# Loads of attention's weights moved from ScalarE's queue to SyncE's, and the combine's layer norm taken tile by tile

**Profile.** One profiled execution on the slowest core, in us unless ns is written; L12 is line 12 of the kernel. 1 busy time (PEld: TensorE's weight loads), 2 busy tenths in 40 slices (PEclk: granted clock), 3 DMA queues, 4 the chain that ended last, 5 costly groups with the idle time before them and its releaser, 6 DMA issues. The chain is left out here.

```text
span 1903.8 us, 28904 instructions
## 1 busy us (share of the span) xinstructions
PE 1689.7 (89%) x10260; PEld 836.9 (44%) x10261; DVE 1080.3 (57%) x2353; ACT 695.7 (37%) x1412; POOL 458.9 (24%) x523
## 2 busy tenths in 40 slices
PE   5488778769999925999999999999879999999999
PEld 2334334336666612444444444444444444444444
DVE  6857677422222236878888887777574334334332
ACT  4323232213222314766666666666341111111000
POOL 3000000257777723323323422222100000000000
PEclk8589899879999968999999999999989999999999
DMA  6232633155555443000000100000030101000001
GB/s 193 80 119 96 194 116 119 67 184 170 176 168 172 162 168 125 12 1 23 23 2 12 34 1 1 1 2 1 3 131 22 45 1 45 23 1 1 1 33 57
DMA packets 68427, 132.61 MB, mean 70 GB/s; under 512 B 15185, under 2 KB 25809, under 8 KB 66769
## 3 DMA queue, kind: packets, MB, share of 16 engines
q1 hardware_dynamic: 52976, 80.12, 12.5%
q0 software_dynamic: 11616, 43.52, 7.0%
q10 hardware_dynamic: 3712, 7.34, 1.1%
HBM read 88.75 MB, written 42.21 MB: 69 GB/s over the span
## 5 line engine op out<-in xcount | busy, mean ns | idle before, releaser
L1892 POOL TENSOR_SCALAR p<-p,rinv 128x512 f32<-128x512 f32 x256 | 184.3, 732 | 431.8 <-DVE rinv L2105 431.8
L2035 ACT ACTIVATE p<-psS,nmx 128x512 f32<-128x512 f32 x256 | 173.5, 682 | 137.1 <-DVE nmx L2109 137.0
L2114 DVE TENSOR_TENSOR pT<-psT,pT 128x512 f16<-128x512 f32 x256 | 174.5, 682 | 49.6 <-ACT pT L2028 49.5
L1595 ACT ACTIVATE f_silu<-f_psG 128x512 f32<-128x512 f32 x64 | 38.2, 597 | 397.0 <-PE f_psU L155 397.0
L2028 ACT ACTIVATE pT<-psT 128x512 f16<-128x512 f32 x256 | 138.9, 595 | 82.4 <-PE psT L1935 79.7
L1644 DVE SCALAR_TENSOR_TENSOR f_silu<-f_psU,f_silu 128x512 f32<-128x512 f32 x64 | 44.2, 691 | 217.5 <-ACT f_silu L1595 217.5
L2109 DVE TENSOR_REDUCE nmx<-psS 128x1 f32<-128x512 f32 x256 | 163.7, 680 | 3.9 <-PE psS L1921 1.9
L1908 PE MATMUL psQK<-xT_later,wqc 128*128 128x512 f16 x384 | 96.5, 389 | 15.1 <-DVE K L2090 15.1
L1935 PE MATMUL psT<-ident,p 64*128 64x64 f32 x2048 | 91.5, 229 | 17.3 <-DVE pT L2114 17.2
L1921 PE MATMUL psS<-K,Q 64*128 64x512 f16 x768 | 105.8, 381 | 1.0 <-ACT p L2035 1.0
L153 PE MATMUL f_psG<-xT_later,f_w 128*128 128x512 f16 x256 | 97.7, 382 | 9.0 <-DVE xT_later L133 9.0
(11 more groups left out here) (312 smaller groups left out, 3582.7 us busy)
## 6 DMA issues: line engine op xcount, KB each, us to landing
e_raw<-in_w_e POOLq DMA_DIRECT2D x19, 768.0 KB, 4.9
f_raw<-in_w SPq DMA_DIRECT2D x12, 1024.0 KB, 4.8
expert_inputs<-zeros SPq DMA_DIRECT2D x8, 1280.0 KB, 6.1
e_x<-expert_inputs SPq DMA_DIRECT2D x39, 256.0 KB, 2.8
expert_outputs<-e_y SPq DMA_DIRECT2D x39, 256.0 KB, 2.1
x<-in_x SPq DMA_DIRECT2D x4, 1024.0 KB, 6.0
r_wo<-in_woT SPq DMA_DIRECT2D x16, 256.0 KB, 3.6
r_wq<-in_wq SPq DMA_DIRECT2D x16, 256.0 KB, 3.5
```

Source lines behind the costliest of these rows:

```text
L1892: nc.gpsimd.tensor_scalar(p32[n % 2][h][:, :], p32[n % 2][h][:, :], rinv[:, n % 2, h:h + 1], 1.0, ALU.mult, ALU.mult).then_inc(s_norm, 1)
L2035: nc.scalar.activation(p32[i][h][:, :], psS[h][:, :], ACT.Exp, bias=nmx[:, i, h:h + 1], accum_out=rsum[:, i, h:h + 1]).then_inc(s_exp, 1)
L2114: nc.vector.tensor_tensor(half_of(n, part, 1), turned_half(part), half_of(n, part, 0), ALU.subtract).then_inc(s_tlo, 1)
```

**Old kernel.**

| what | value |
|---|---|
| time before, median of 3 runs | 1910.81 us (1908.67 to 1918.25) |
| the profiled execution, its own time | 1905.57 us |
| its span in the trace | 1903.8 us |
| PE, DVE, ACT, POOL busy | 89%, 57%, 37%, 24% |
| granted TensorE clock at 704 to 705 us, at 719 to 721 us, at 723 to 725 us | 1.00, 0.50, 1.00 |
| PE busy at 706 to 719 us | 0.00 of 13.00 us |
| DMA share at 684 to 688 us, at 706 to 719 us | 1.01, 1.01 |

**Task.**

```python
    y = jnp.einsum('ned,ne->nd', expert_out, expert_mask)      # layer 0, two experts a token
    y = y + hs @ sw2.T
    ...
    x = x + _L0_ffn_ref(_layernorm(x, axis=-1), ...)
    x = x + _L1_xattn_ref(_layernorm(x, axis=-1), ctx_512, ...)

    # inside _L1_xattn_ref
    q_hk = (hidden_q @ Wq.T).reshape(b, s, H, K)
    q_big = jnp.einsum('bshk,hkq->bshq', q_hk, w_kc_q)
    q_r = jnp.einsum('bshq,hqr->bhsr', q_big, W_qr)
    k_r = jnp.einsum('bld,hdr->bhlr', kv_rope, W_kr)
    attn = jax.nn.softmax(jnp.einsum('bhsr,bhlr->bhsl', q_r, k_r), axis=-1)
    ctx_c = jnp.einsum('bhsl,bld->bhsd', attn, kv_rope)
    ctx_lat = jnp.einsum('bhsd,hkd->bshk', ctx_c, w_kc_kv)
    out = ctx_lat.reshape(b, s, H * K) @ Wo.T
```

**Modification.**

`wqc` of the head pairs 2 to 7 is issued by SyncE in the combine's block, behind what it already loads there, and its semaphore becomes a part of `keep`; the loads of `wvo` and of the six later `kvs` are issued by SyncE in the attention's block; ScalarE issues no loads there any more. The combine's layer norm, until now by operation over four tiles, goes tile by tile: add, statistics, root, normalise, and the low half of the tile before.

```diff
@@ def attention(self, sc):
+        self.s_wqc = sc.sem("wqc_back")
@@ def stage_combine(nc, keep, scratch):
-        ln = LayerNorm(sc, keep, "ln2", xn, ps_T)
+        st, mv = sc.sb("ln2_stats", [P, NT, 6]), sc.sb("ln2_meanvar", [P, NT, 2])
+        std, rstd = sc.sb("ln2_std", [P, NT]), sc.sb("ln2_rstd", [P, NT])
+        s_var, s_std, s_xn, s_xt, s_hi = (sc.sem("ln2_" + n) for n in ("var", "std", "xn", "transposed", "hi"))
@@ sync
             wqc_back(sp, keep, scratch, 0, 2, s_w)
+            wqc_back(sp, keep, scratch, 2, H // 2, keep.s_wqc)
             sp.wait_ge(s_w, 64)
@@ scalar
-            ln.root(nc, a, 0, 0)
-            ln.highs(nc, a, 0)
+            for n in range(NT + 1):
+                if n < NT:
+                    a.wait_ge(s_var, n + 1)
+                    nc.scalar.activation(std[:, n:n + 1], mv[:, n, 1:2], ACT.Sqrt, bias=keep.eps[:, 0:1]).then_inc(s_std, 1)
+                if n > 0:
+                    a.wait_ge(s_xt, n)
+                    nc.scalar.activation(keep.xT[:, 0, :, 0, (n - 1) * P:n * P],
+                                         ps_T[n - 1][:, :].rearrange("p (k t) -> p k t", k=KD), ACT.Copy).then_inc(s_hi, 1)
@@ vector
+            def lower(n):
+                v.wait_ge(s_hi, n + 1)
+                nc.vector.tensor_tensor(keep.xT[:, 0, :, 1, n * P:(n + 1) * P],
+                                        ps_T[n][:, :].rearrange("p (k t) -> p k t", k=KD),
+                                        keep.xT[:, 0, :, 0, n * P:(n + 1) * P], ALU.subtract)
+
             for n in range(NT):
                 v.wait_ge(s_y[n], 32)
                 xs = keep.x[:, n, :]
                 for c in range(2):
                     nc.vector.scalar_tensor_tensor(xs, y[n][c][:, :], keep.gates[:, c, n:n + 1], xs, ALU.mult, ALU.add)
                     v.drain()
-            ln.stats(nc, v, 0)
-            ln.rows(nc, v, 0)
-            ln.lows(nc, v, 0)
+                nc.vector.bn_stats(st[:, n, :], xs)
+                v.drain()
+                nc.vector.bn_aggr(mv[:, n, :], st[:, n, :]).then_inc(s_var, 1)
+                v.wait_ge(s_std, n + 1)
+                nc.vector.reciprocal(rstd[:, n:n + 1], std[:, n:n + 1])
+                v.drain()
+                nc.vector.tensor_scalar(xn[n][:, :], xs, mv[:, n, 0:1], rstd[:, n:n + 1], ALU.subtract,
+                                        ALU.mult).then_inc(s_xn, 1)
+                if n > 0:
+                    lower(n - 1)
+            lower(NT - 1)
@@ tensor
-            ln.transposes(nc, pe, 0)
+            for n in range(NT):
+                pe.wait_ge(s_xn, n + 1)
+                for k in range(KD):
+                    last = nc.tensor.transpose(ps_T[n][:, k * P:(k + 1) * P], xn[n][:, k * P:(k + 1) * P], keep.ident[:, :])
+                last.then_inc(s_xt, 1)
@@ def stage_attention(nc, keep, scratch):
-        s_wqc, s_wvo, s_kvs = sc.sem("wqc_back"), sc.sem("wvo_back"), sc.sem("kvs_back")
+        s_wqc, s_wvo, s_kvs = keep.s_wqc, sc.sem("wvo_back"), sc.sem("kvs_back")
...
+        @block.sync
+        def _(sp):
+            sp.dma_start(keep.wvo[:, :, :, :].rearrange("p h l n -> p h (l n)"),
+                         scratch.wvo[:, :, :].rearrange("h p n -> p h n")).then_inc(s_wvo, 16)
+            for b in range(1, B):
+                kvs_back(sp, keep, scratch, b, s_kvs)
@@ scalar
-            a.dma_start(keep.wqc[:, 2:H // 2, :, :, :].rearrange("p h k l r -> p h (k l r)"),
-                        scratch.wqc[2:H // 2, :, :].rearrange("h p r -> p h r")).then_inc(s_wqc, 16)
-            a.dma_start(keep.wvo[:, :, :, :].rearrange("p h l n -> p h (l n)"),
-                        scratch.wvo[:, :, :].rearrange("h p n -> p h n")).then_inc(s_wvo, 16)
-            for b in range(1, B):
-                for n in (b, B + b):
-                    a.dma_start(keep.kvs[:, n, :, :].rearrange("p l s -> p (l s)"), scratch.kvs[n, :, :]).then_inc(s_kvs, 16)
             keys(0)
             queries(0)
             keys(1)
```

**Estimate beforehand.** It took ScalarE's own loads to set the pace at attention's start and VectorE to be the path in the combine; 13.0 - 2.3 - 0.6, about 10 us, gave 1900.8 us, between 1895 and 1906.

**After the run.** Run time stayed within half a per cent, down by 0.48%.

| | before | after |
|---|---|---|
| median | 1911.51 us | 1903.49 us |
| lowest to highest | 1908.67 to 1918.25 | 1899.63 to 1906.33 |
| profiled execution: its time, its span | 1905.57, 1903.8 us | 1903.73, 1902.0 us |

The ratio is 0.9952, 95% interval 0.9937 to 0.9967: about 0.5% faster, 8.0 us by the medians, 9.2 us by the ratio.

A forecast was written before the change was run, and what follows sets the result against it.

The forecast's parts named there:

- 13.0 us would come off the path: Start of attention: with the loads on SyncE, ScalarE can copy the keys at 704.9 instead of 717.90, 13.0 us less.
- SyncE's own stall would cost nothing: Attention's loads: SyncE has no compute, and what it brings is wanted later than it lands, so its stall costs nothing.
- the tile-by-tile norm would lose 2.3 us: Combine: VectorE's chain goes from 15.8 to 18.1 us, 2.3 more, because the trip to ScalarE is paid four times.
- the extra wqc load would not delay the first gather: Combine: wqc queues behind SyncE's earlier loads; only later tiles, for which there is time, feel it; no cost given.
- the clock would stand at 0.50 for the keys: keys(0) in attention: transposes in short groups leave TensorE's clock at 0.50, costing 0.6 us more.
- the queries would run as before: queries(0) in attention: TensorE's clock as before the change, so no term in the sum.
- at worst wqc would take 4 us from the first gather: Strongest way to slower: also the clock at 0.50 through attention's opening, some 10 us; 1915 us; chance of slower 0.02.
- a gain above half a per cent and one below it: Whole kernel: faster, chance 0.53, or same, chance 0.45, with 1900.8 us close to the bound of half a per cent.

**Why the prediction was nearly right.**

The main cause of the measured 0.5% is ScalarE. Before, it handed out eight loads at the start of attention, and the keys of the first head pair, ready in PSUM at 704.90 us, were copied out at 717.90, when the last load had been handed out. With all loads on SyncE, as in the change, that wait fell from 13.0 to 0.04 us. Two runs isolate it. With all the loads moved and the layer norm left as it was the kernel took 1900.34 us, ratio 0.9940 (0.9924 to 0.9956); with only the last six loads moved the wait was 0.21 us and the time 1898.85, ratio 0.9944 (0.9924 to 0.9965). With the layer norm alone changed the wait stayed, and the ratio was 1.0017 (0.9995 to 1.0040).

Point by point:

- That 13.0 us would come off the path: right, to 0.1 us. The step from "ScalarE idle, released by issue" to "ScalarE stands in its own loads" was read from two neighbouring rows, the handing out that ends at 717.85 and the copy that starts at 717.90.
- That SyncE's own stall would cost nothing: right. It stood 9.4 us in the same six loads, and nothing waited for it. The Trainium skill, "Trainium Kernel Development and Optimization", Key Constraints, says that loads issued from several engines run on the same 16 DMA engines, so that spreading them saves only the issuing engine's time. The traces agree: what the change gains is the 13.0 us of ScalarE's issue time, and the transfers went on interfering with each other (with the extra wqc load the gathers landed after 7.2 and 7.3 us in the median, without it after 5.4 to 5.8).
- That the tile-by-tile norm would lose 2.3 us: right in kind, 2.7 measured (VectorE's chain 15.8 to 18.5 us, and 18.5 again with the norm alone). The aggregate, root and reciprocal take 0.78 us (697.08 to 697.86) for each of four tiles, 3.1, where four tiles had shared 1.07; statistics one by one take 0.77 each, 3.1 in place of 2.5. VectorE had been busy nearly without a gap, so there was little idle time for the new order to fill. This cost is read from the traces: the ratio with the norm alone, 1.0017, does not exclude no change, and the change's 0.9952 and the 0.9940 with the loads alone overlap.
- That the extra wqc load would not delay the first gather and be felt only by later tiles, for which there is time: half right. The first add came 1.0 us later with the change, which the sum left out; but with the norm alone and no extra load it came 0.8 later too, so the load isn't shown to be the cause. That it does slow the later gathers is shown: with the loads moved and the norm by operation each of three tiles waited 0.6 to 0.7 us, and the chain was 1.7 us longer. With the norm tile by tile these waits vanish under the work on the tile before: given the moved loads, the new order costs the chain 1.0 us (17.5 to 18.5), not 2.7. So up to the last low half the change costs 3.6 us, while its halves alone cost 2.3 (loads) and 3.4 (norm), 5.7 together; these are single traces.
- That the clock would stand at 0.50 for the keys, 0.6 us: right, 1.13 to 1.74 us from the end of the combine. That the queries would run as before: missed, 4.99 us, not 4.51, as the clock averaged 0.54 over them and 0.60 before.
- That at worst wqc would take 4 us from the first gather and the clock stay at 0.50 through attention's opening: it did not come to that. The first add was 1.0 us later, the clock was at 1.00 from 30 us after the first exponential on, and the rest of attention took 0.2 us longer.

The forecast's sum, 13.0 us off, 2.3 for the norm and 0.6 for the keys back, was 10 us; the ratio says 9.2 and the traces 8.0. Missing from it were the 1.0 us of the first gather and the 0.5 us of the queries, and the norm cost 0.4 more than its term. So 1900.8 was forecast and 1903.49 came, inside the range. The forecast took a gain above half a per cent and one below it for nearly as likely (0.53 and 0.45), and the interval, 0.9937 to 0.9967, does not decide between them.

What stays open is why the first add came 9.2 and 9.3 us after the block's first load in two traces and 9.9 to 10.2 us in three; each is a single execution.

**What to carry to other kernels.**

An engine that computes should not hand out a train of large loads ahead of work that others wait for: give them to one that has nothing else to do. Here ScalarE could keep the first two, 5.6 MB (wait 0.21 us); the six behind them held it. Look for "issue" as the releaser of a long idle time beside a handing out that ends at the same moment. Working tile by tile can hide an engine's waits for its tiles (three of 0.6 to 0.7 us here), but each trip to another engine is paid once for every tile; here that was more than it hid, 18.5 us in place of 17.5 with the same loads moved. Look, before splitting, at the idle time in the rows that the split would fill.

**What was not expected of the hardware.**

Handing out a load can take far longer than its size suggests, by what stands ahead of it in its queue. The same six loads took ScalarE 12.78 us behind wqc and wvo (5.6 MB), SyncE 9.43 us behind wvo (4 MB), and SyncE 4.25 us with nothing ahead in its own queue, though wqc and wvo stood in ScalarE's. The longest single one took 9.38, 5.39 and 1.24 us. The Trainium skill, "Perfetto Trace Analysis", DMA Instruction — HWDGE (DVE, Sync), says that the issuing sequencer is free only when all descriptors are generated, and that these may be more than the descriptor buffer holds; these times agree with it, though no row shows the buffer itself.

TensorE's clock fell between the keys and the queries although the keys ran at 1.00: with the six loads alone moved, queries(0) began 1.6 us after the keys' last matmul, at 0.50, and took 5.30 us. With all the loads moved and the norm by operation, queries(0) began 1.4 us after the keys, was at 0.50 from 715.5 to 717.0 us and took 4.45, no longer than the 4.51 of before. What the fall of the clock costs in these first matmuls so differs from one execution to the next.
